# Third layer of a graph network: one gathered tile in 64 fetched row by row from SyncE's queue

## Chip, cores and metric

The kernel runs on one core of one Trainium2 chip. The metric is the device time in microseconds of one execution. Engines are named TensorE (PE), VectorE (DVE), ScalarE (ACT), GpSimd (POOL) and SyncE (SP); PEld is TensorE's weight load, and a q behind an engine's name means its instruction queue.

## What is computed

Four message-passing layers over 12,500 nodes with 64 features and 400,000 edges sorted by destination. Each layer normalises x, clips it at zero to h, and adds the layer's result to x. The third layer, which the change touches, is:

```python
h = jnp.concatenate([x[row], edge_attr], axis=1)
h = jax.nn.relu(h @ W1 + b1)
h = h @ W2 + b2
agg = scatter_mean(h, col, x.shape[0])
g = jnp.concatenate([x, agg], axis=1)
g = jax.nn.relu(g @ W3 + b3)
return g @ W4 + b4
```

Layer one takes a maximum over edges, layer two is two mean aggregations, layer four a plain sum over edges (`segment_sum(feat[src], dst)`).

## The kernel before

**Tiles and slots.** The 400,000 edges make 3,125 tiles of 128 edges. Four tiles (SLOT) make a slot; there are 782 slots (EVEN) in the third layer. Sixteen slots (CYCLE) make a cycle of the code: cycle 0 is written apart, cycles 1 to 47 are what `cycles` (L359) unrolls and loops over, and 14 slots are left (CYCLES = 48). The product x @ W1's upper part for all nodes is made beforehand and stored in HBM as `r_table`, one row of 128 floats (512 B) a node, so that an edge needs one row of it and its own attributes.

**One slot of the third layer**, for slot n, buffer s = n mod 4:
- SyncE loads the attributes (`even_attributes`, L580), one DMA of 64 KB, once the product of slot n-4 is done (semaphore l2_pre).
- GpSimd (`even_gathers`, L731) waits for ScalarE's indices and issues four indirect DMAs, one a tile, 128 rows of 512 B each, into `rows[:, s, k]`.
- TensorE (`pre2`, L2093) multiplies the attributes by w_e into one of two PSUM banks, once slot n-2 is joined.
- VectorE (`join2`, L1550) waits for the rows, then for the product, and adds them into `act`: the join, L1555.
- ScalarE (`relu2`, L899) takes the relu and then writes the indices of slot n+4 into `idx` (L763).
- TensorE (`sum_even`, L2150, matmuls L2156) multiplies with the one-hots two slots later; VectorE adds that to the accumulator one slot later still (`add_even`, L1644, L1653) and makes the one-hots of slot n+1 (L1193).

**What shares the loop.** From cycle 6 on, the units of the fourth layer run between: in 14 of 16 slots TensorE multiplies strips of an adjacency matrix by the finished nodes (`node_unit`, L2174, L2178). SyncE loads each strip of 448 KB (`strip`, L596, issued at L604) into one of two buffers, two slots behind its place in the cycle, once the unit before in that buffer is done (l3_unit). VectorE totals each unit (L1685, L1693) and does the work of the finished nodes (L1707 to L1736).

**What sets the order.** Every engine's queue is in program order: in a slot SyncE issues its attribute load, then its strip; VectorE its join, the adding up of slot n-3 and the one-hots, then a unit's total, then node work. Nothing overtakes a waiting instruction. Rows of r_table are read by GpSimd's gathers alone. A register for an address is filled by a load from SBUF (`values_load_multi_w_load_instructions`), as VectorE does for the block of a slot (L1645) and TensorE's queue does in layer one (L1941).

```python
pool.wait_ge(S("l2_idx"), i * SLOTS + (s + 1))
...
sp.wait_ge(S("l2_pre"), n + (1 - SLOTS))
...
dve.wait_ge(S(f"l2_rows{s}"), i * (16 * SLOT) + 16 * SLOT)
dve.wait_ge(S("l2_pre"), n + 1)
```

Of the kernel before, what the change touches and what calls it, by code (L numbers as in the profile page):

```python
# [22 lines left out]
F32 = mybir.dt.float32  # L23
# [9 lines left out]
PART = 128  # L33
# [71 lines left out]
TAIL_UNITS = BLOCKS - UNITS  # L105
TAIL_STATIC = TAIL_UNITS - 6 * STRIPS
DONE_TILE = SLOT * (CYCLE + LAG - 2)
NEAR_EARLY = 34
# [6 lines left out]
def gnn_kernel(nc, A, out):  # L115
    ctx = ExitStack()
    with ctx:
# [3 lines left out]
        def dram(name, shape, dt=F32):  # L121
# [9 lines left out]
        FINISHED = {"tail_normed": ("group_rows", GROUP_BATCHES), "tail_top": ("map_done", MAP_BATCHES), "tail_rest": ("map_rel", 2), "tail_mid": ("map_src", 2),  # L131
                    "z_top": ("q_staged", CHUNKS), "z_mid": ("group_done", GROUP_BATCHES), "z_rest": ("l0_h", CHUNKS)}

# [8 lines left out]
        def earlier(name):  # L142
            return FINISHED[name][1]
# [23 lines left out]
        rel_st = sb("rel_st", [PART, STEP_COLS], I16)  # L167
        block_row = sb("block_row", [1, STEP_COLS], I16)
        tile_row = sb("tile_row", [PART, STEP_COLS], I16)
        last_row = sb("last_row", [PART, BLOCKS], I32)  # L170
# [167 lines left out]
        edges = big[:, 0:2 * EVEN_COLS].bitcast(I32).rearrange("p (k t) -> p k t", k=2)  # L338
        masks = tile_row[:, 0:4 * EVEN_COLS // SLOT].bitcast(F32).rearrange("p (k n) -> p k n", k=2)
        L3 = dict(sums=rows[:, 0, 0, :].rearrange("p (b f) -> p b f", b=2))  # L340

        def bad_groups(eng):

            eng.wait_ge(S("bad_known"), 1)
            _, (bad,) = nc.values_load_multi_w_load_instructions(bad_row[0:1, 0:1], engines=[eng.engine], min_val=0,
                                                                 max_val=GROUPS + PART * (EVEN + HALF_B))
            return bad

        block = ctx.enter_context(nc.Block())
# [8 lines left out]

        def cycles(eng, slot, node, unit, spans=((0, LOOPED),)):  # L359

            for j in range(CYCLE):
                slot(1, j)
                if j >= LAG:
                    node(0, j - LAG)
            with eng.Fori(NODE_FROM, DENSE_FROM) as c:
                for j in range(CYCLE):
                    slot(c, j)
                    node_at(node, c, j)
            for first, last in spans:
                with eng.Fori(first, last) as g:  # L370
                    with eng.Fori(0, SPAN // 2) as i:
                        for j in range(CYCLE):
                            slot(g * SPAN + i + DENSE_FROM, j)
                            unit(g, i, j, 0, first)
                            node_at(node, g * SPAN + i + DENSE_FROM, j)
                    for j in range(CYCLE):
                        slot(g * SPAN + (SPAN // 2 + DENSE_FROM), j)
                        unit(g, SPAN // 2, j, 1, first)
                        node_at(node, g * SPAN + (SPAN // 2 + DENSE_FROM), j)
                    with eng.Fori(SPAN // 2 + 1, SPAN) as i:  # L380
                        for j in range(CYCLE):
                            slot(g * SPAN + i + DENSE_FROM, j)
                            unit(g, i, j, 2, first)
                            node_at(node, g * SPAN + i + DENSE_FROM, j)
            for j in range(CYCLE):
                slot(CYCLES, j)
                unit(LOOPED, 0, j, 0, LOOPED)
                node_at(node, CYCLES, j)

        def unit_of(g, i, n, part):  # L390
# [28 lines left out]
        def _(sp):  # L419
# [153 lines left out]
            with sp.If(bad == 0):  # L573
# [33 lines left out]
                edge = FIRST_B[1] // SPAN_BLOCKS  # L607
                cycles(sp, slot, lambda p, j: None, strip, ((0, edge), (edge, LOOPED)))

# [41 lines left out]
        def _(pool):  # L651
# [71 lines left out]
            for c in range(CHUNKS):  # L723
                if c >= 2:
                    pool.wait_ge(S(f"l0_max{c % 2}"), c // 2 * (16 * CH))
                for g in range(c * CH, (c + 1) * CH):
# [3 lines left out]
                                                 ).then_inc(S(f"l0_max{c % 2}"), 16)  # L730
            def even_gathers(i, s):  # L731
                pool.wait_ge(S("l2_idx"), i * SLOTS + (s + 1))
                pool.sem_inc(S("pool_begun"), 1)
                for k in range(SLOT):
                    nc.gpsimd.indirect_dma_start(  # L735
# [298 lines left out]
        def _(dve):  # L1034
# [563 lines left out]
            with dve.If(bad == 0):  # L1598
# [68 lines left out]
                with dve.Fori(1, CYCLE // SLOTS) as i:  # L1667
                    for s in range(SLOTS):
                        join2(i * SLOTS + s, s, i)
                        gather_even(i * SLOTS + (s - 3), (s - 3) % SLOTS, i + (s - 3) // SLOTS)  # L1670

                def slot(c, j):
                    i, s = c * (CYCLE // SLOTS) + j // SLOTS, j % SLOTS
                    if not isinstance(c, int) or c * CYCLE + j < EVEN:
                        join2(c * CYCLE + j, s, i)
                    if not isinstance(c, int) or c * CYCLE + j - 3 < EVEN:
# [642 lines left out]
```

## Time and profile before

| what | value |
|---|---|
| median of 3 runs | 13,417.21 us (13,417.16 to 13,424.45) |
| profiled execution, whole | 13,417.2 us |
| its span | 13,415.4 us |
| granted TensorE clock, mean | 0.703 |
| busy share of the span: PE, PEld, DVE, ACT, POOL | 70%, 59%, 48%, 20%, 47% |
| first and last gather from r_table | 8,091.8 and 13,276.0 us |

The three runs and the profiled execution agree, so the profile's times can be set against the median directly. The third layer's loop is the stretch between the first and the last gather. Busy shares over the whole span mix it with the first two layers. A DMA's issue is not counted as busy time; it is seen in the timeline under SPq.

### The profile page before, as it was taken

Reading aid. Unit: us, or ns where it says so; the run is one execution under the profiler, and the core shown is the slowest. Engines: PE = TensorE matmul, PEld = TensorE weight load, DVE = VectorE, ACT = ScalarE, POOL = GpSimd, SP = SyncE. Lnnn points to the kernel's source line nnn. Section 1 sums busy time; section 2 is a strip of 40 time slices with the busy share of each in tenths; the row PEclk is TensorE's granted clock in tenths of the full one; section 3 lists DMA queues with packets and bytes.
Section 4 is the critical chain, followed back from the end, with each engine's and each line's share of the span. In section 5 each row is a group of like instructions: output and inputs, shape, how many; then the busy total and the mean of one; then the engine's idle time right before and its main releaser. Section 6 shows DMA issues by size and latency. Waiting matters only on the chain.

```text
span 13415.4 us, 226040 instructions
## 1 busy us (share of the span) xinstructions
PE 9350.5 (70%) x64328; PEld 7877.9 (59%) x64329; DVE 6379.3 (48%) x13543; ACT 2695.5 (20%) x6328; POOL 6311.0 (47%) x6640
## 2 busy tenths in 40 slices
PE   4555555556566666663999996677777777777778
PEld 3444444444444444443999995566666666666667
DVE  6555555555555655555112123344444444444445
ACT  1333333333333333331000001111111111111110
POOL 4555555555555555553000005555555555555553
PEclk5666666666666666666999995566667666766667
DMA  2333333333333333334999992133333333333335
GB/s 72 111 120 117 115 122 121 120 113 119 121 121 122 122 121 120 116 123 136 355 356 349 378 378 68 54 110 110 110 109 111 110 107 109 111 111 110 110 112 193
DMA packets 916677, 1942.30 MB, mean 145 GB/s; under 512 B 204803, under 2 KB 604641, under 8 KB 865763
## 3 DMA queue, kind: packets, MB, share of 16 engines
q1 hardware_dynamic: 676304, 1603.67, 34.1%
q0 software_dynamic: 213392, 325.18, 9.3%
q10 hardware_dynamic: 26626, 9.63, 0.3%
q8 instruction: 112, 1.84, 0.1%
q14 instruction: 243, 1.98, 0.0%
HBM read 1493.04 MB, written 444.79 MB: 144 GB/s over the span
## 4 chain that ended last, share of the span: by engine, by line
PE 44%; another core or an unknown queue 21%; issue 19%; DVE 10%; DVEq 3%; ACT 2%; DMA 1%; ACTq 0%; SPq 0%; POOLq 0%
PE ps L2079 12%; PE ps L1952 6%; PE ps L1994 5%; PE ps L2156 4%; PE ps L2178 4%; PE ps L2099 4%; PE ps L1973 3%; PE ps L1965 2%; PE ps L1982 2%; DVE oh L1193 2%; DVE oh_hot L1314 2%; DVE l_part L1685 1%; DVE big L1653 1%; DVEq L1645 1%
## 5 line engine op out<-in xcount | busy, mean ns | idle before, releaser
L677 POOL DMA_INDIRECT rows<-q_table,idx x3232 | 3056.4, 946 | 2596.7 <-ACT idx L807 1657.3
L735 POOL DMA_INDIRECT rows<-r_table,idx x3128 | 2964.8, 948 | 2228.3 <-ACT idx L763 1303.5
L824 ACT CAST xh<-ps 128x784 f32 (+1 forms) x1616 | 1338.6, 828 | 3423.9 <-remote 1838.0
L2156 PE MATMUL ps<-act,oh 128*128 128x128 f32 x6256 | 1417.1, 385 | 836.7 <-issue 420.2
L1555 DVE TENSOR_TENSOR act<-ps,rows 128x512 f32<-128x512 f32 x782 | 539.4, 690 | 2782.9 <-remote 2237.0
L2079 PE MATMUL ps<-big,ring 128*128 128x195 bf16 (+1 forms) x19208 | 1703.5, 248 | 183.2 <-remote 70.7
L2079 PEld LDWEIGHTS ps<-big,ring 128*128 128x128 bf16 x19208 | 1660.5, 98 | 202.3 <-remote 72.2
L2156 PEld LDWEIGHTS ps<-act,oh 128*128 128x128 f32 x6256 | 1179.6, 276 | 1019.8 <-issue 544.5
L2178 PE MATMUL ps<-big 128*128 (+1 forms) x8764 | 1261.6, 311 | 297.1 <-issue 269.6
L1314 DVE TENSOR_TENSOR oh_hot<-ps,codes 128x1568 bf16<-128x1568 f32 x809 | 1428.7, 1766 | 0.0
L2099 PE MATMUL ps<-w_e,ea 32*128 32x128 f32 x6256 | 1288.5, 355 | 199.0 <-issue 189.4
L1982 PE MATMUL ps<-ident,big 128*128 128x128 f32 x1616 | 482.9, 398 | 1345.5 <-issue 1035.4
L902 ACT ACTIVATE act<-act 128x512 f32<-128x512 f32 x782 | 492.4, 630 | 4585.1 <-DVE act L1555 3765.6
L2099 PEld LDWEIGHTS ps<-w_e,ea 32*128 32x128 f32 x6256 | 1069.0, 249 | 409.2 <-issue 391.7
L2178 PEld LDWEIGHTS ps<-big 128*128 128x128 bf16 x8764 | 1048.6, 126 | 443.1 <-issue 378.6
L1952 PE MATMUL ps<-big,ohT 128*128 x9708 | 1247.2, 226 | 27.3 <-issue 25.7
L1994 PE MATMUL ps<-oh_hot,oh_low 128*128 128x196 bf16 x6464 | 1174.0, 325 | 29.1 <-issue 23.5
L1952 PEld LDWEIGHTS ps<-big,ohT 128*128 128x128 bf16 x9708 | 975.4, 106 | 353.0 <-issue 67.7
L1314 DVE TENSOR_TENSOR oh_low<-ps,codes 128x1024 bf16<-128x1024 f32 x809 | 987.4, 1221 | 338.8 <-PE ps L1994 218.2
L1297 DVE TENSOR_TENSOR big<-ps,rows 128x256 f32<-128x256 f32 x808 | 339.9, 421 | 1664.9 <-remote 1605.4
L1965 PE MATMUL ps<-ident,big 128*128 128x128 f32 x1616 | 468.9, 387 | 926.5 <-ACT big L837 742.9
L1982 PEld LDWEIGHTS ps<-ident,big 128*128 128x128 f32 x1616 | 265.1, 205 | 1427.1 <-issue 1421.5
(309 smaller groups left out, 8113.8 us busy)
## 6 DMA issues: line engine op xcount, KB each, us to landing
ring<-adjacency SPq DMA_DIRECT2D x196, 1792.0 KB
big<-adjacency SPq DMA_DIRECT2D x626, 448.0 KB, 7.8
ring<-adjacency SPq DMA_DIRECT2D x196, 1344.0 KB
adjacency<-xh SPq DMA_DIRECT2D x202, 896.0 KB
adjacency<-xh SPq DMA_DIRECT2D x202, 672.0 KB
rel_row<-step_rel SPq DMA_DIRECT2D x405, 256.0 KB
scan_table<-big SPq DMA_DIRECT2D x404, 256.0 KB
rows<-q_table,idx POOLq DMA_INDIRECT x3232
```

The source lines that it names most:

```text
L677: nc.gpsimd.indirect_dma_start(out=rows0[:, s, k, :], out_offset=None, in_=q_table, in_offset=bass.IndirectOffsetOnAxis(idx[:, s, k:k + 1] ...
L735: nc.gpsimd.indirect_dma_start(out=rows[:, s, k, :], out_offset=None, in_=r_table, in_offset=bass.IndirectOffsetOnAxis(idx[:, s, k:k + 1], ...
L824: nc.scalar.copy(adj_out[:, bass.ds(b % 2, 1), :, at:at + HALF_G * GROUP].rearrange("p o h (g j) -> p g (o h) j", j=GROUP), built[:, :, 0: ...
L1314: return vec.tensor_tensor(one_hots[:, (s + 1) % 2, :, :], ps[:, 3, at:at + width].unsqueeze(1).to_broadcast([PART, SLOT_G, width]), codes ...
L1952: ins = mm(ps[:, 0, k * D:(k + 1) * D], L0E["ohT"][:, s % 2, k * PART:(k + 1) * PART], p_split[:, bass.ds(got[k], 1), piece, :].rearrange( ...
L1965: ins = nc.tensor.transpose(ps[:, 1, j * PART:(j + 1) * PART], L0E["joined"][:, s % 2, j * PART:(j + 1) * PART], ident[:, :])
L1982: ins = nc.tensor.transpose(ps[:, 1, PAIRS_E + j * PART:PAIRS_E + (j + 1) * PART], L0E["scan"][:, s % 2, j * PART:(j + 1) * PART], ident[: ...
L1994: ins = mm(ps[:, 4 + g // 2, at:at + HOT], ADJ["oh_low"][:, s % 2, g, :], ADJ["oh_hot"][:, s % 2, g, :], start=True, stop=True)
L2079: ins = mm(ps[:, k // 2, 0:3 * width], RING["adj"][:, k // 2, source, :], t[:, source, :, :].rearrange("p k f -> p (k f)"), start=source = ...
L2099: ins = mm(ps[:, s % 2, k * HID:(k + 1) * HID], L2E["ea"][:, s, k, :], w_e[:, :], start=True, stop=True)
L2156: ins = mm(ps[:, 4 + s % 2, 0:HID], L2E["oh"][:, s, k, :], L2E["act"][:, s, k, :], start=k == 0, stop=k == SLOT - 1)
L2178: ins = mm(ps[:, 2 + k, o * 3 * D:(o + 1) * 3 * D], strip[:, o, h, :], NODE["pieces"][:, bass.ds(group * SRC_G + h, 1), :].rearrange("p o ...
```

## The change

In cycles 1 to 47 the last tile of the cycle (tile 63 of its 64, the fourth of slot 15) is no longer gathered by GpSimd. SyncE loads the 128 source ids of that tile from a table in HBM into SBUF at slot 4, and then fetches the rows one by one: for each, a register is filled with the id and a DMA of one row of 512 B is issued from r_table into one partition of a new buffer. The rows are shared out as `SP_ROWS` has it: eight or nine in each of the slots 5 to 15 (94 rows) and 34 in slots 0 to 3 of the next cycle. They come behind the attribute load and the strip of the slot in SyncE's queue. Ahead of the first, SyncE waits for the list, and for the join of the cycle before (one buffer). VectorE's join of slot 15 waits for 128 landings and is cut in two. Cycle 0 and the 14 slots at the end stay as they were. The buffers lie in the free part of a tile that is there already (`maps`), and the two semaphores are old ones that are used again.

```diff
+FETCH_J = CYCLE - 1
+FETCH_TILE = FETCH_J * SLOT + SLOT - 1
+FETCH_SP = PART
+SP_FROM = 5
+SP_ROWS = (9, 9, 8, 8, 0) + (9, 9, 9, 9, 9, 9, 8, 8, 8, 8, 8)
...
+        def fetch_list(eng, c, first, count, name):
+            eng.dma_start(fetch_ids[:, first:first + count], A["tile_table"][bass.ds(c * (CYCLE * SLOT) + FETCH_TILE, 1), first:first + count]
+                          ).then_inc(S(name), 16)
+
+        def fetch_rows(eng, first, count):
+            _, nodes = nc.values_load_multi_w_load_instructions(
+                fetch_ids[:, first:first + count], engines=[eng.engine], min_val=0, max_val=NODES - 1,
+                skip_runtime_bounds_check_because="a source of an edge is a node")
+            for k in range(count):
+                eng.dma_start(fetched[first + k:first + k + 1, :], r_table[bass.ds(nodes[k], 1), :]).then_inc(S("fetched"), 16)
...
+                def fetch(c, j):
+                    if j < SP_FROM - 1:
+                        if not isinstance(c, int) or c > 1:
+                            fetch_rows(sp, FETCH_SP + sum(SP_ROWS[:j]) - sum(SP_ROWS[:SP_FROM]), SP_ROWS[j])
+                    elif not isinstance(c, int) or c < CYCLES:
+                        if j == SP_FROM - 1:
+                            fetch_list(sp, c, 0, FETCH_SP, "fetch_sp")
+                        else:
+                            if j == SP_FROM:
+                                sp.wait_ge(S("fetch_sp"), earlier("fetch_sp") + c * 16)
+                                sp.wait_ge(S("l2_joined"), c * CYCLE)
+                                sp.sem_inc(S("pool_begun"), 1)
+                            fetch_rows(sp, sum(SP_ROWS[SP_FROM:j]), SP_ROWS[j])
+                cycles(sp, slot, lambda p, j: None, strip, ((0, edge), (edge, LOOPED)), fetch)
...
-                with pool.Fori(0, EVEN // SLOTS) as i:
+                with pool.Fori(0, CYCLE // SLOTS) as i:
                     for s in range(SLOTS):
                         even_gathers(i, s)
-                for s in range(EVEN % SLOTS):
-                    even_gathers(EVEN // SLOTS, s)
+                with pool.Fori(1, CYCLES) as c:
+                    for j in range(CYCLE):
+                        even_gathers(c * (CYCLE // SLOTS) + j // SLOTS, j % SLOTS, SLOT - 1 if j == FETCH_J else SLOT)
+                for j in range(LEFT):
+                    even_gathers(CYCLES * (CYCLE // SLOTS) + j // SLOTS, j % SLOTS)
...
+                def join_even(c, j):
+                    n, s = c * CYCLE + j, j % SLOTS
+                    here = isinstance(c, int) and c == CYCLES or j != FETCH_J
...
+                    dve.wait_ge(S("l2_pre"), n + 1)
+                    if not here:
+                        dve.wait_ge(S("fetched"), earlier("fetched") + c * (16 * PART))
+                        vec.tensor_tensor(L2E["act"][:, s, SLOT - 1, :], ps[:, s % 2, (SLOT - 1) * HID:], fetched, ALU.add)
+                    some = SLOT if here else SLOT - 1
+                    vec.tensor_tensor(L2E["act"][:, s, 0:some, :].rearrange("p k f -> p (k f)"), ps[:, s % 2, 0:some * HID],
+                                      rows[:, s, 0:some, :].rearrange("p k f -> p (k f)"), ALU.add).then_inc(S("l2_joined"), 1)
```

`cycles` gets one more argument, `after(c, j)`, which it calls at the end of each slot; SyncE's queue passes `fetch`, the others nothing.

## Rows read from the trace of the kernel before

**Rows 1.** The page: the span; GpSimd's gathers (busy us, mean ns, idle before).

```profile
span 13415.4 us, 226040 instructions
...
L735 POOL DMA_INDIRECT rows<-r_table,idx x3128 | 2964.8, 948 | 2228.3 <-ACT idx L763 1303.5
```

**Rows 2.** Windows: PE, PEld, DVE, ACT, POOL busy (instructions), PEclk, DMA share, GB/s.

```profile
8400.00:8500.00 100.00, 59.03 (x255) 51.81 (x254) 33.15 (x119) 11.81 (x34) 58.42 (x62) 0.53 0.18 51
12000.00:12100.00 100.00, 74.82 (x446) 64.83 (x445) 45.78 (x151) 12.36 (x36) 56.67 (x60) 0.73 0.39 114
```

**Rows 3.** Groups of VectorE, 9000 to 13200 us: the joins.

```profile
L1555 DVE TENSOR_TENSOR act<-ps,rows 128x512 f32<-128x512 f32 x628 | 433.3, 690 | 2189.1 <-remote 1747.1 <-PE ps L2099 261.7 <-issue 174.7
```

**Rows 4.** Waits of GpSimd, 9500 to 13000 us (us in total, times, longest).

```profile
POOL rows L735 <- ACT idx L763: 902.7, 241, 5.1
POOL rows L735 <- issue: 612.0, 1854, 2.4
```

**Rows 5.** Timeline before cycle 6 (start, us, what, idle before and releaser).

```profile
8426.81 0.69 DVE L1555 TENSOR_TENSOR act<-ps,rows 128x512 f32<-128x512 f32 x1 [9.91 <-remote]
...
8436.31 0.69 DVE L1555 TENSOR_TENSOR act<-ps,rows 128x512 f32<-128x512 f32 x1 [2.01 <-PE ps L2099]
...
8442.15 2.07 PE L2099 MATMUL ps<-w_e,ea 32*128 32x128 f32 x8
...
8449.53 0.94 POOL L735 DMA_INDIRECT rows<-r_table,idx  x1 [0.30 <-issue]
8453.37 0.69 DVE L1555 TENSOR_TENSOR act<-ps,rows 128x512 f32<-128x512 f32 x1 [15.02 <-remote]
```

**Rows 6.** Timeline of a pair of joins beside the units.

```profile
11016.34 0.94 POOL L735 DMA_INDIRECT rows<-r_table,idx  x1 [0.31 <-issue]
11018.30 0.69 DVE L1555 TENSOR_TENSOR act<-ps,rows 128x512 f32<-128x512 f32 x1 [7.01 <-issue]
11018.44 0.32 SPq L584 DMA_DIRECT2D ea<-edge_attr_T  x1
...
11020.54 0.94 POOL L735 DMA_INDIRECT rows<-r_table,idx  x1 [3.25 <-ACT idx L763]
...
11021.18 0.69 DVE L1555 TENSOR_TENSOR act<-ps,rows 128x512 f32<-128x512 f32 x1
```

**Rows 7.** Timeline after the last gather.

```profile
13281.28 0.69 DVE L1555 TENSOR_TENSOR act<-ps,rows 128x512 f32<-128x512 f32 x1 [0.45 <-PE ps L2099]
...
13284.60 0.69 DVE L1555 TENSOR_TENSOR act<-ps,rows 128x512 f32<-128x512 f32 x1 [0.55 <-PE ps L2099]
```

**Rows 8.** Waits of SyncE's queue, 9000 to 13200 us.

```profile
SPq L604 <- remote: 1621.8, 224, 13.7
SPq L584 <- remote: 807.4, 165, 13.0
SPq L604 <- PE ps L2178: 375.5, 121, 10.1
SPq L584 <- PE ps L2099: 338.4, 155, 11.8
```

**Rows 9.** Line L584 on SyncE's queue (ns: least, median, most).

```profile
L584 SPq FUSED_REGOPS  x525: 52/60/60, 9504.7 to 12999.5; - x175
L584 SPq MOVE ea<-edge_attr_T x525: 15/29/38, 9504.8 to 12999.6; - x175
```

**Rows 10.** Timeline of SyncE's queue at the start: two DMAs of one row.

```profile
31.99 0.45 SPq L440 DMA_DIRECT2D w_r<-L_gnn_b  x1
...
35.45 0.25 SPq L448 DMA_DIRECT2D b_agg<-L_gnn_b  x1
```

**Rows 11.** Line L1941, register loads of four on TensorE's queue (ns: least, median, most).

```profile
L1941 PEldq TENSOR_LOAD <-block_row x809: 10/988/4012, 316.1 to 6131.3; - x162
```

**Rows 12.** Line L345, SyncE's load of one register (ns).

```profile
L345 SPq TENSOR_LOAD <-bad_row x1: 627/627/627, 6167.5 to 6167.5; - x1
```

**Rows 13.** The page, DMA issues: KB each, us from issue to landing.

```profile
small<-scan_table SPq DMA_DIRECT2D x1, 32.0 KB, 2.8
```

More of the change, by code:

```diff
@@ L131, in gnn_kernel @@
         FINISHED = {"tail_normed": ("group_rows", GROUP_BATCHES), "tail_top": ("map_done", MAP_BATCHES), "tail_rest": ("map_rel", 2), "tail_mid": ("map_src", 2),
-                    "z_top": ("q_staged", CHUNKS), "z_mid": ("group_done", GROUP_BATCHES), "z_rest": ("l0_h", CHUNKS)}
+                    "z_top": ("q_staged", CHUNKS), "z_mid": ("group_done", GROUP_BATCHES), "z_rest": ("l0_h", CHUNKS),
+                    "fetch_sp": ("grains_loaded", 16), "fetched": ("steps_stored", 32)}
         def S(name):
@@ L167, in gnn_kernel @@
         rel_st = sb("rel_st", [PART, STEP_COLS], I16)
-        block_row = sb("block_row", [1, STEP_COLS], I16)
-        tile_row = sb("tile_row", [PART, STEP_COLS], I16)
+        maps = sb("maps", [PART, 2 * STEP_COLS], I16)
+        block_row, tile_row = maps[0:1, 0:STEP_COLS], maps[:, STEP_COLS:]
         last_row = sb("last_row", [PART, BLOCKS], I32)
@@ L339, in gnn_kernel @@
         masks = tile_row[:, 0:4 * EVEN_COLS // SLOT].bitcast(F32).rearrange("p (k n) -> p k n", k=2)
+        fetch_at = EVEN_COLS // SLOT + 2 * PART
+        fetch_ids = maps[0:1, EVEN_COLS // SLOT:fetch_at].bitcast(I32)
+        fetched = maps[:, fetch_at:fetch_at + 2 * HID].bitcast(F32)
         L3 = dict(sums=rows[:, 0, 0, :].rearrange("p (b f) -> p b f", b=2))
@@ L357, in node_at, with cycles @@
                 node(c - 2, j + LAG)
-        def cycles(eng, slot, node, unit, spans=((0, LOOPED),)):
+        def cycles(eng, slot, node, unit, spans=((0, LOOPED),), after=lambda c, j: None):
             for j in range(CYCLE):
@@ L364, in cycles @@
                     node(0, j - LAG)
+                after(1, j)
             with eng.Fori(NODE_FROM, DENSE_FROM) as c:
@@ L368, in cycles @@
                     node_at(node, c, j)
+                    after(c, j)
             for first, last in spans:
@@ L375, in cycles @@
                             node_at(node, g * SPAN + i + DENSE_FROM, j)
+                            after(g * SPAN + i + DENSE_FROM, j)
                     for j in range(CYCLE):
@@ L379, in cycles @@
                         node_at(node, g * SPAN + (SPAN // 2 + DENSE_FROM), j)
+                        after(g * SPAN + (SPAN // 2 + DENSE_FROM), j)
                     with eng.Fori(SPAN // 2 + 1, SPAN) as i:
@@ L384, in cycles @@
                             node_at(node, g * SPAN + i + DENSE_FROM, j)
+                            after(g * SPAN + i + DENSE_FROM, j)
             for j in range(CYCLE):
@@ L388, in cycles @@
                 node_at(node, CYCLES, j)
+                after(CYCLES, j)
         def unit_of(g, i, n, part):
@@ L607, in _ @@
                 edge = FIRST_B[1] // SPAN_BLOCKS
-                cycles(sp, slot, lambda p, j: None, strip, ((0, edge), (edge, LOOPED)))
+                def fetch(c, j):
[12 more added lines that the diff above has]
+                cycles(sp, slot, lambda p, j: None, strip, ((0, edge), (edge, LOOPED)), fetch)
                 sp.wait_ge(S("l2_added"), 2 * EVEN)
@@ L730, in _, with even_gathers @@
                                                  ).then_inc(S(f"l0_max{c % 2}"), 16)
-            def even_gathers(i, s):
+            def even_gathers(i, s, count=SLOT):
                 pool.wait_ge(S("l2_idx"), i * SLOTS + (s + 1))
                 pool.sem_inc(S("pool_begun"), 1)
-                for k in range(SLOT):
+                for k in range(count):
                     nc.gpsimd.indirect_dma_start(
@@ L1670, in _ @@
                         gather_even(i * SLOTS + (s - 3), (s - 3) % SLOTS, i + (s - 3) // SLOTS)
+                def join_even(c, j):
+                    n, s = c * CYCLE + j, j % SLOTS
+                    here = isinstance(c, int) and c == CYCLES or j != FETCH_J
+                    count = 16 * SLOT * (j // SLOTS + 1)
+                    if s != FETCH_J % SLOTS:
+                        dve.wait_ge(S(f"l2_rows{s}"), c * (16 * CYCLE) + count)
+                    else:
+                        dve.wait_ge(S(f"l2_rows{s}"), c * (16 * CYCLE - 16) + (count + (16 if here else 0)))
+                    dve.wait_ge(S("l2_pre"), n + 1)
[5 more added lines that the diff above has]
+                                      rows[:, s, 0:some, :].rearrange("p k f -> p (k f)"), ALU.add).then_inc(S("l2_joined"), 1)
                 def slot(c, j):
@@ L1674, in slot @@
                     if not isinstance(c, int) or c * CYCLE + j < EVEN:
-                        join2(c * CYCLE + j, s, i)
+                        join_even(c, j)
                     if not isinstance(c, int) or c * CYCLE + j - 3 < EVEN:
```

## The prediction

> **What bounds the kernel now.** I read the page first: the profiled execution spans 13,415.4 us and took 13,417.2 us in all, which is the median of the three runs (13,417.21), so sums made against it need no shift. The change touches the third layer alone, the part in which GpSimd gathers rows of r_table, about 5,190 us of the span (its 3,128 gathers are busy 2,964.8 us and have 2,228.3 us of idle time before them [rows 1]). In the view by windows the reader is to see that two stretches of 100 us hold 62 and 60 gathers, although in the later one TensorE runs 446 matmuls instead of 255 [rows 2]: adding the units of the next layer to TensorE hardly moved the rate. VectorE's 628 joins in 4,200 us give 6.69 us a slot [rows 3], so 107.0 us for a cycle of 16 slots, and VectorE is idle before them. GpSimd is not full either: a gather goes out every 0.94 + 0.30 = 1.25 us (a slot 5.0 us), with a pause of 902.7/241 = 3.7 us for ScalarE's indices after some eight gathers [rows 4].
>
> The timeline says how the two hang together. A join needs the gathered rows and TensorE's attribute product. The join at 8453.37 had waited 15.0 us; its rows had been gathered at the start of the burst, as the indices run four slots ahead, and TensorE's last product group began at 8442.15; it started 2.9 us after GpSimd's last gather of a burst ended (8449.53 + 0.94) [rows 5]. The same is seen at 11018.30, 1.0 us after the last gather of a burst of eight (11016.34 + 0.94) [rows 6]. When the gathers have ended altogether, joins follow one another every 3.3 us (13281.28, 13284.60) [rows 7]. So a burst of gathers holds back the product's release, a pause lets two to four joins through, and these give the indices of the next burst. GpSimd's burst is the pacemaker, in a loop through join, relu and indices. I read this from times that coincide; nothing in the trace names the mechanism.
>
> **What goes.** Cycles 1 to 47 issue 63 gathers instead of 64: 47 gathers fewer. At the pitch of 1.25 us that is 47 x 1.25 = 59 us; if each gather stands for its share of the cycle (107.0/64 = 1.67 us), 79 us. I take 1.25, since a pause remains for every burst. Below nothing: if the gathers don't pace, it is worth 0. The Trainium skill (SBUF — State Buffer, Who interferes with whom) says that only the port pair shared by VectorE and GpSimd causes contention, and TensorE shares none with them. By that rule gathers could not hold back TensorE, the trace's coincidence would have another cause, and this term would be nothing instead of 59 us; the trace leans against it, without proof.
>
> **What VectorE gets.** The join of slot 15 is cut in two, with one more wait: at most one more operation of 0.69 us [rows 3], 47 x 0.69 = 32 us if nothing hid it. VectorE is idle for 2,189 us of this stretch before its joins [rows 3], so I take nothing here; without that cover it would be 32 us.
>
> **What SyncE gets.** Before, it is free most of the time: its waits sum to 1621.8 + 807.4 + 375.5 + 338.4 = 3,143 of 4,200 us [rows 8], which leaves 1.68 us of work a slot, 26.9 us a cycle. The change adds per cycle one list load, 15 register loads and 128 one-row DMAs, each with address work.
> - One row: the address work before an issue is 0.06 + 0.03 us [rows 9], with gaps of some 0.05 us between instructions, and a DMA of one row took 0.25 us issued behind another such one, 0.45 us behind bigger ones [rows 10]. I take 0.44 us, since rows here follow rows: 128 x 0.44 = 56.3 us. Bounds 0.34 (no gaps) and 0.64: 43.5 and 82 us.
> - Register loads: one register took SyncE 0.63 us [rows 12], four took TensorE's queue 0.99 us [rows 11], so 0.12 us for each further one: 15 x 0.63 + 113 x 0.12 = 23.0 us. Bounds: 9.4 us if a load costs the same however many registers it fills, 128 x 0.25 = 32 us if it goes by the register.
> - The list load: 0.5 us.
> Sum 26.9 + 56.3 + 23.0 + 0.5 = 106.7 us a cycle, bounds 80 and 141, against a cycle of 107.0. SyncE goes from a quarter used to full. It has nothing left with which to catch up.
>
> **The new wait.** SyncE is four slots ahead by its own count, but its wait for slot (c+1, 3) is for the product of slot (c, 15): the reader sees its attribute load at 11018.44 let go together with the join at 11018.30 [rows 6]. The last eight rows of the tile are issued behind that wait, and the join of (c, 15) needs them. So each cycle this join comes late by one slot of SyncE's work, 1.68 + 0.63 + 7 x 0.12 + 8 x 0.44 = 6.7 us, plus the landing. The nearest small load landed 2.8 us after its issue [rows 13]: 9.5 us together. If the join is the second of a pair, SyncE has also the slot before to do, 6.7 us, less the 2.9 us that lie between two joins of a pair (11018.30, 11021.18 [rows 6]): 13.3 us. The Trainium skill (DMA: Bandwidth & Descriptors, Anatomy of one DMA) puts a DMA's fixed cost at about 2.0 us, most of it the wait for the write to be confirmed; with that the join would be 0.8 us less late. Behind the waiting join stand on VectorE the adding up of slot n-3, the one-hots of slot n+1, the unit's total and the node work; on them wait ScalarE (relu, indices), through it GpSimd, and TensorE for its two buffers.
>
> What is lost of 9.5 to 13.3 us? Normally the pair is followed by eight gathers (10 us) and a pause of 3.3 us before the next [rows 6]. Now the join of slot 14 gives four gathers, GpSimd then rests some 8 to 11 us instead of 3.3, and TensorE works freely in the rest, so that more joins than two follow at once and the next burst is longer, as from 8426.81 to 8436.31, where four joins went through [rows 5]. Bounds: nothing lost if this catches up wholly, 13.3 us if not at all. I take one slot, 6.7 us, half of the upper bound: catching up needs SyncE to run attributes, strips and the next rows faster than its average, and it has no spare time. The strips have only two buffers, and stand in SyncE's queue behind nine rows.
>
> **Sum.** 47 x (6.7 - 1.25) = 256 us: 13,417.2 + 256 = 13,673 us.
>
> **Rivals.**
> - A, the forecast: a slot lost in each cycle, SyncE just full. 13,673, own range 13,480 to 13,830 (2.6 to 10 us lost a cycle). Chance 0.37.
> - B, SyncE becomes the bound: decides once its work is over 107.0 + 5.4 = 112.4 us a cycle, so from some 0.49 us a row. At 124 us, half way to the upper bound, 47 x (124 - 107) + 256 = 1,055 us: 14,472; at 141 us over 15,000. For it: 0.45 us for one of the two rows; against it: the row nearest in kind took 0.25 us. Chance 0.15.
> - C, faster: the late join is absorbed, because rows are cheap (0.34 us, loads 9.4 us: SyncE at 80 of 107 us), the eight rows need 3.4 us plus 2.8, and TensorE uses GpSimd's rest. Then the gain of the gathers stands: 59 to 79 us, 13,338 to 13,358. It decides where less than 1.25 us of the lateness is left in a cycle. For it: rows are landed long before a join and GpSimd's queue is ahead by up to four slots, so the loop has slack. Chance 0.28.
> - D, they cancel: 0.7 to 1.8 us lost a cycle, 13,391 to 13,443. Chance 0.15.
> - E, the change takes gathers away but these paced nothing: 47 x 6.7 = 315 us, 13,732. That is what the skill's rule on ports (SBUF — State Buffer) comes to. Chance 0.05.
>
> What a measurement of this kernel can tell from no change is about 0.2%, 27 us. Faster C 0.28, same D 0.15, slower A, B and E 0.57. The range runs from 13,350, within C, to 13,950, past A and into B; some 0.14 of B and a little of C are left out.
>
> **What would show it.** In the changed kernel's profile: SyncE's waits in 9000 to 13200 should fall from 3,143 us to a few hundred; one row should take SyncE about 0.44 us from issue to issue; joins of a cycle should show one long wait for the fetched rows, and GpSimd one rest of 8 to 11 us a cycle; joins in 4,200 us should fall from 628 to some 598; layers one and two should be unchanged. I am wrong if SyncE still waits over 1,000 us (C), or if it never waits (B), or if the join of slot 15 starts right after TensorE's product although the rows were issued behind it.

## The result, and the profile after

The changed kernel took 14,964.78 us (median of 8 runs, 14,937.54 to 14,979.58), the kernel before on the same chip 13,421.42 us (8 runs, 13,415.12 to 13,442.23): a ratio of 1.1147, 95% interval 1.1135 to 1.1159, so 1,543 us more. Forecast were 13,673 us and a range up to 13,950. The side was right, the size was not. The profiled execution took 14,981.1 us.

**The page.** The span, the chain that ended last (shares by engine, then by line), and the gathers from r_table.

```profile
span 14979.3 us, 244911 instructions
...
PE 32%; SPq 26%; issue 23%; another core or an unknown queue 11%; DVE 4%; ACT 2%; DMA 1%; ACTq 0%; DVEq 0%; POOL 0%; POOLq 0%
SPq L367 14%; PE ps L2138 11%; SPq L363 7%; PE ps L2011 5%; PE ps L2053 5%; PE ps L2032 3%; SPq L610 2%; PE ps L2237 2%; SPq L630 2%; PE ps L2024 2%; PE ps L2041 2%; DVE oh_hot L1357 1%; PE ps L2215 1%; PE ps L2158 1%
...
L775 POOL DMA_INDIRECT rows<-r_table,idx x3081 | 2925.4, 950 | 3822.6 <-ACT idx L806 2981.1
```

SyncE's queue (SPq) is now a quarter of the chain, by its row DMAs (L367) and its register loads (L363). The 47 gathers are gone (3,128 to 3,081, [rows 1]) and GpSimd's idle time before its gathers rose from 2,228 to 3,823 us.

**Waits of SyncE's queue**, 9000 to 13200 us (us in total, times, longest):

```profile
SPq L630 <- PE ps L2237: 219.7, 39, 11.0
SPq L630 <- remote: 131.0, 18, 11.7
SPq L610 <- PE ps L2158: 22.8, 8, 4.3
SPq L610 <- remote: 5.8, 2, 2.9
```

They sum to 379 us against 3,143 in [rows 8]. **VectorE's joins** in the same stretch, first from the groups, then its two largest waits, then GpSimd's largest:

```profile
L1728 DVE TENSOR_TENSOR act<-ps,rows 128x384 f32<-128x384 f32 (+1 forms) x479 | 326.8, 682 | 1975.3 <-PE ps L2158 1319.3 <-remote 564.6 <-issue 90.6
```

```profile
DVE act L1728 <- PE ps L2158: 1319.3, 263, 8.3
DVE act L1726 <- DMA maps<-r_table: 704.0, 30, 25.8
```

```profile
POOL rows L775 <- ACT idx L806: 1909.9, 377, 25.2
```

There are 479 joins where there were 628 [rows 3]: 8.77 us a slot, 140.3 us a cycle against 107.0. The cycle grew by 33.3 us, and 47 x 33.3 = 1,565 us is what the profiled execution lost (14,981.1 less 13,417.2). The layers before are as they were: the first gather from r_table starts at 8,095.7 us, before at 8,091.8. TensorE's granted clock between 9000 and 12600 fell from 0.69 to 0.59, and its busy share from 75% to 63%; e2 below, whose joins wait for no row, has 0.60. The 30 joins that need fetched rows (L1726) waited 704.0/30 = 23.5 us each, and GpSimd rested as long.

**Timeline of one such join** (start, length, engine, line, what; x9 is nine DMAs in a row, the length runs from the first's start to the last's end).

```profile
10967.04 0.69 DVE L1728 TENSOR_TENSOR act<-ps,rows 128x512 f32<-128x512 f32 x1 [2.57 <-PE ps L2158]
10970.20 1.15 PE L2158 MATMUL ps<-w_e,ea 32*128 32x128 f32 x8
10970.45 6.69 SPq L367 DMA_DIRECT2D maps<-r_table  x9
10973.06 0.94 POOL L775 DMA_INDIRECT rows<-r_table,idx  x1 [0.30 <-issue]
10980.02 3.56 SPq L367 DMA_DIRECT2D maps<-r_table  x9
10985.99 3.17 SPq L367 DMA_DIRECT2D maps<-r_table  x8
10991.75 3.19 SPq L367 DMA_DIRECT2D maps<-r_table  x8
10995.90 0.29 DVE L1726 TENSOR_TENSOR act<-ps,maps 128x128 f32<-128x128 f32 x1 [24.79 <-DMA maps<-r_table]
10998.21 0.97 POOL L775 DMA_INDIRECT rows<-r_table,idx  x1 [24.21 <-ACT idx L806]
```

The product for the join was done at 10971.4, and GpSimd's last gather at 10974.0. Of the four groups of rows of slots 0 to 3 of the next cycle (9, 9, 8, 8) the first had only begun (10970.45). SyncE did four slots of its work while everything else stood, and the join came 1 us after the last of them (10991.75 + 3.19 = 10994.94). I had expected one or two slots: SyncE was to be four slots ahead and held only by its wait for the product. It is nowhere ahead.

**Timeline of SyncE's rows beside GpSimd's gathers**, one cycle later (of each burst of gathers the first or last row stands).

```profile
11021.31 8.70 SPq L367 DMA_DIRECT2D maps<-r_table  x9
11025.45 0.94 POOL L775 DMA_INDIRECT rows<-r_table,idx  x1 [0.30 <-issue]
11030.49 0.95 POOL L775 DMA_INDIRECT rows<-r_table,idx  x1 [4.09 <-ACT idx L806]
11033.55 8.62 SPq L367 DMA_DIRECT2D maps<-r_table  x9
11039.29 0.94 POOL L775 DMA_INDIRECT rows<-r_table,idx  x1 [0.30 <-issue]
11044.29 0.94 POOL L775 DMA_INDIRECT rows<-r_table,idx  x1 [4.05 <-ACT idx L806]
11045.73 4.45 SPq L367 DMA_DIRECT2D maps<-r_table  x9
11048.03 0.95 POOL L775 DMA_INDIRECT rows<-r_table,idx  x1 [0.30 <-issue]
...
11112.77 0.95 POOL L775 DMA_INDIRECT rows<-r_table,idx  x1 [0.30 <-issue]
11119.78 3.56 SPq L367 DMA_DIRECT2D maps<-r_table  x9
```

The same nine DMAs take 8.6 to 8.7 us where most of the time lies in a burst of eight gathers (the second of them runs from 11030.49 to 11040.2), 4.45 us beside a burst of four, and 3.56 us when GpSimd rests. In between stand groups that lie only partly in a burst, and the length does not follow the overlap strictly: the first of the two long ones ran on for 3.6 us after its burst. One row is (3.56 - 0.23)/8 = 0.42 us in the rest, near my 0.44, and (8.62 - 0.23)/8 = 1.05 us in the mean of the other, with 0.23 us for the last DMA itself. The view of the two source lines (ns: least, median, most) shows the median and hides this:

```profile
L367 SPq DMA_DIRECT2D maps<-r_table x3835: 2/228/1391, 9000.2 to 13199.2; - x192
L363 SPq TENSOR_LOAD <-maps x449: 11/1857/2106, 9006.8 to 13193.1; - x150
```

### The profile page after: what moved, and what is told of

It is laid out like the page before. It is cut to its first block, busy times and chain, and to the rows that moved or that the text cites. A ratio compares the mean times of both kernels' runs of the same rounds, so it can differ in the third digit from the quotient of the medians.

```text
span 14979.3 us, 244911 instructions
## 1 busy us (share of the span) xinstructions
PE 9693.7 (65%) x64328; PEld 8180.6 (55%) x64329; DVE 6385.0 (43%) x13590; ACT 2694.3 (18%) x6328; POOL 6281.0 (42%) x6593
## 4 chain that ended last, share of the span: by engine, by line
PE 32%; SPq 26%; issue 23%; another core or an unknown queue 11%; DVE 4%; ACT 2%; DMA 1%; ACTq 0%; DVEq 0%; POOL 0%; POOLq 0%
SPq L367 14%; PE ps L2138 11%; SPq L363 7%; PE ps L2011 5%; PE ps L2053 5%; PE ps L2032 3%; SPq L610 2%; PE ps L2237 2%; SPq L630 2%; PE ps L2024 2%; PE ps L2041 2%; DVE oh_hot L1357 1%; PE ps L2215 1%; PE ps L2158 1%
## 5 line engine op out<-in xcount | busy, mean ns | idle before, releaser
L775 POOL DMA_INDIRECT rows<-r_table,idx x3081 | 2925.4, 950 | 3822.6 <-ACT idx L806 2981.1
L2215 PE MATMUL ps<-act,oh 128*128 128x128 f32 x6256 | 1449.8, 400 | 1339.3 <-DVE big L1696 1170.4
L2215 PEld LDWEIGHTS ps<-act,oh 128*128 128x128 f32 x6256 | 1226.7, 290 | 1516.3 <-DVE big L1696 1172.7
L2237 PE MATMUL ps<-big 128*128 (+1 forms) x8764 | 1375.6, 338 | 958.7 <-DMA big<-adjacency 854.9
L2237 PEld LDWEIGHTS ps<-big 128*128 128x128 bf16 x8764 | 1124.6, 135 | 1146.4 <-issue 747.6
L2158 PE MATMUL ps<-w_e,ea 32*128 32x128 f32 x6256 | 1408.7, 387 | 249.8 <-DMA ea<-edge_attr_T 156.9
L2158 PEld LDWEIGHTS ps<-w_e,ea 32*128 32x128 f32 x6256 | 1193.5, 279 | 466.5 <-issue 436.8
```

The lines of the kernel that those rows point to most:

```text
L775: nc.gpsimd.indirect_dma_start(out=rows[:, s, k, :], out_offset=None, in_=r_table, in_offset=bass.IndirectOffsetOnAxis(idx[:, s, k:k + 1], ...
L2158: ins = mm(ps[:, s % 2, k * HID:(k + 1) * HID], L2E["ea"][:, s, k, :], w_e[:, :], start=True, stop=True)
L2215: ins = mm(ps[:, 4 + s % 2, 0:HID], L2E["oh"][:, s, k, :], L2E["act"][:, s, k, :], start=k == 0, stop=k == SLOT - 1)
L2237: ins = mm(ps[:, 2 + k, o * 3 * D:(o + 1) * 3 * D], strip[:, o, h, :], NODE["pieces"][:, bass.ds(group * SRC_G + h, 1), :].rearrange("p o ...
```

## The experiments

They ran on four chips (e1 to e4, e5 to e8, e9 to e11, e12), on which the kernel before takes 13,205 to 13,222 us, so each time is compared by its ratio to the kernel before on the same chip. 1% is 132 us there, or 2.8 us for each of the 47 cycles. The kernel before was profiled only in the execution of 13,417 us, so the 107.0 us of its cycle are about 1.5% long for these chips. Cycles are 3,600 us divided by the joins between 9000 and 12600, times 16.

Two theories stood at the start. **Work**: SyncE's new work is more than a cycle, and the loop runs at its speed. **Wait**: the work fits, and it is the late join of slot 15 that costs.

**e1_no_fetch**: the 47 gathers left out, nobody fetches the tile; the join stays cut in two.

```diff
-cycles(sp, slot, lambda p, j: None, strip, ((0, edge), (edge, LOOPED)), fetch)
+cycles(sp, slot, lambda p, j: None, strip, ((0, edge), (edge, LOOPED)))
-dve.wait_ge(S("fetched"), earlier("fetched") + c * (16 * PART))
-vec.tensor_tensor(..., ps[...], fetched, ALU.add)
+vec.tensor_tensor(..., ps[...], rows[:, s, SLOT - 1, :], ALU.add)
```

> GpSimd's 47 gathers are left out and nothing stands in for them: the fourth tile of slot 15 is joined with the rows left in the buffer four slots before, and SyncE's queue is that of the kernel before. Theory (GpSimd's gathers pace the third layer): 59 to 79 us faster than before, 13,342 to 13,362 us. Rival (gathers pace nothing, TensorE does): within 15 us of before, 13,421 us.

Measured 13,132.91 us, ratio 0.9944 (0.9931 to 0.9958): 72.5 us less, 1.54 us a gather, a cycle of 104.2 us. The interval is 55 to 91 us, so a gather less is worth something, and the term of 59 to 79 us holds.

```profile
L1727 DVE TENSOR_TENSOR act<-ps,rows 128x512 f32<-128x512 f32 (+1 forms) x553 | 376.6, 681 | 1720.3 <-remote 1346.0 <-PE ps L2157 230.1 <-issue 141.8
```

**e2_no_wait**: all of SyncE's work, but the join doesn't wait for it.

```diff
-sp.wait_ge(S("l2_joined"), c * CYCLE)
+sp.wait_ge(S("fetched"), earlier("fetched") + (c - 1) * (16 * PART))
-dve.wait_ge(S("fetched"), earlier("fetched") + c * (16 * PART))
-vec.tensor_tensor(..., ps[...], fetched, ALU.add)
+vec.tensor_tensor(..., ps[...], rows[:, s, SLOT - 1, :], ALU.add)
```

> SyncE issues all list loads, register loads and 128 rows a cycle as in the change, but VectorE does not wait for them: the fourth tile of slot 15 is joined with stale rows. Theory (SyncE's queue is full, 127 us of work in a cycle that took 140): most of the loss stays, 14,300 to 14,900 us. Rival (the late join of slot 15, 23.5 us of wait a cycle, is the loss): the loss goes, 13,340 to 13,500 us.

Measured 14,244.03 us, ratio 1.0795 (1.0779 to 1.0812). Its waits of SyncE's queue, 9000 to 13000 us, are all of these:

```profile
SPq L645 <- DMA maps<-tile_table: 3.7, 3, 1.5
SPq L610 <- remote: 0.7, 1, 0.7
```

Its joins, 9000 to 12600 us:

```profile
L1728 DVE TENSOR_TENSOR act<-ps,rows 128x512 f32<-128x512 f32 x449 | 306.4, 682 | 2143.9 <-PE ps L2158 1629.3 <-remote 423.4 <-issue 91.1
```

SyncE waits 4 us in 4,000: it is full, at 449 joins in 3,600 us, or 128.3 us a cycle, and paces the loop with nobody waiting for the rows. That is the larger part of the loss: 1.0795 - 0.9944 = 8.5 points. Wait alone is out. How it reaches TensorE is seen in TensorE's waits, 9000 to 13000 us:

```profile
PE ps L2237 <- DMA big<-adjacency: 1183.4, 309, 21.1
```

The strips, which stand behind the rows in SyncE's queue, come late.

**e3_fixed_rows**: the row DMAs and the wait kept, but fixed addresses, no register loads and no address work.

```diff
-_, nodes = nc.values_load_multi_w_load_instructions(...)
-eng.dma_start(fetched[...], r_table[bass.ds(nodes[k], 1), :])
+eng.dma_start(fetched[...], r_table[(first + k) * 97:(first + k) * 97 + 1, :])
```

> As the change, join's wait kept, but each row DMA has a fixed address: no register loads (24 us a cycle in the profile after) and no address instructions, 128 row DMAs a cycle as before. It fetches wrong rows. Theory (the number of instructions and loads fills SyncE): SyncE's work falls to 70 or 75 us a cycle, the time to 13,400 to 13,650 us, the late join being what is left. Rival (the DMAs themselves, or their landings, are the cost): over 14,300 us.

Measured 13,403.22 us, ratio 1.0156 (1.0141 to 1.0172). SyncE waits again for 1,146 us of 4,000, and VectorE's wait for the rows, 9000 to 13000 us, is

```profile
DVE act L1723 <- DMA maps<-r_table: 310.0, 36, 12.1
```

8.6 us a join: near the 9.5 us that I worked out for a SyncE with time to spare. In the change it is 23.5 us, because SyncE is late by itself.

**e4_loads_only**: list and register loads, no row DMAs, and no wait for them (as in e1, the join takes the rows left in the buffer).

```diff
-for k in range(count):
-    eng.dma_start(fetched[...], r_table[bass.ds(nodes[k], 1), :])
```

> The list load and the 15 register loads a cycle stay, the 128 row DMAs go; the fourth tile of slot 15 is joined with stale rows. Theory (work of SyncE adds up, 27 + 24 us a cycle is far under 107): 13,340 to 13,400 us, as without any fetch. Rival (register loads hold up SyncE's attribute loads and strips enough by themselves): over 13,600 us.

Measured 13,138.74 us, ratio 0.9949 (0.9934 to 0.9964). This one tells nothing of the loads: its trace has no register load on SyncE's queue, since nothing used the registers and they were dropped from the program. It is e1 with a list load, and as fast as e1.

What made SyncE's work 128 us where I had 107? The timeline above points at GpSimd, so the next two take the gathers away.

**e5_no_gathers**: on e1, with GpSimd's gathers of cycles 1 to 47 left out, and with them VectorE's waits for the rows.

```diff
-with pool.Fori(1, CYCLES) as c:
-    for j in range(CYCLE):
-        even_gathers(...)
```

> In cycles 1 to 47 GpSimd issues no gather in the third layer and VectorE doesn't wait for rows; nothing fetches the tile either (stale rows are added). Everything else is as before: attributes, one-hots, joins, relu, indices, products. Theory (GpSimd's bursts of gathers hold back the other engines and so pace the layer): joins go at the rate seen once the gathers are over, about 3.3 to 4 us a slot in place of 6.7, so some 2,000 us less: a ratio of 0.83 to 0.88 to the kernel before. Rival (TensorE's products and the relu chain pace the layer, and the gathers lie beside it): within 200 us of before, 0.985 to 1.0.

Measured 10,994.75 us, ratio 0.8325 (0.8311 to 0.8339): 2,216 us less. Its joins, 9000 to 11000 us:

```profile
L1722 DVE TENSOR_TENSOR act<-ps,rows 128x512 f32<-128x512 f32 x502 | 341.8, 681 | 287.4 <-PE ps L2152 166.0 <-issue 74.3 <-remote 43.6
```

The last of these joins is at 10,866 us, so they take 3.72 us a slot (e1: 6.51), and VectorE is idle before them for a seventh of the time instead of half. Part of that is TensorE's clock. With e1's line first and e5's second (9000 to 10000 us: PE, PEld, DVE, ACT, POOL busy, PEclk, DMA share, GB/s):

```profile
9000.00:10000.00 1000.00, 770.07 (x4467) 664.40 (x4465) 451.04 (x1504) 120.03 (x345) 575.04 (x606) 0.68 0.41 112
```

```profile
9000.00:10000.00 1000.00, 945.82 (x7951) 859.29 (x7949) 799.46 (x2690) 214.37 (x616) 0.00 (x0) 0.95 0.46 129
```

With the gathers gone TensorE is busy almost without a pause, its granted clock is 0.95, near the upper level (2.4 GHz), instead of 0.68, and one and the same matmul of the aggregation takes 300 ns instead of 375. So the 2,216 us hold what the gathers took and what the clock gave back, and this run doesn't divide them. Nor does it say whether the gathers slow the others, or GpSimd's own turn in the loop takes the time, or the rows land late; the next kernel answers the first, for one queue. Against the last speaks the trace of the kernel before: the rows of the joins at 11018.30 and 11021.18 [rows 6] had been gathered in the burst that ended at 11003.4, and GpSimd's DMA queue moved nothing from 11005 to 11009.

**e6_no_gathers_rows**: e2 with the same gathers left out, by the same edit.

```diff
-with pool.Fori(1, CYCLES) as c:
-    for j in range(CYCLE):
-        even_gathers(...)
-dve.wait_ge(S(f"l2_rows{s}"), ...)
+if isinstance(c, int) and c == CYCLES:
+    dve.wait_ge(S(f"l2_rows{s}"), 16 * CYCLE + count)
```

> As e5_no_gathers, but SyncE does all of its new work: list, register loads, 128 row DMAs a cycle with addresses from registers; nobody waits for them. Theory (the steps of 0.7 us in SyncE's queue come from GpSimd's running gathers): the steps vanish, a row takes 0.41 us, SyncE's work is 27 + 53 + 25 = 95 to 105 us a cycle, and the kernel takes 0.95 to 1.0 of before, with SyncE the bound. Rival (SyncE's own register DMAs cost 0.6 us a row whatever GpSimd does): the cycle stays at 128 us and the ratio at 1.08, as in e2_no_wait.

Measured 13,065.33 us, ratio 0.9889 (0.9871 to 0.9906). SyncE is the bound here as well (46.5 us of waits in 3,600), so the time shows its work: 557 joins in 3,600 us are 103.4 us a cycle, 102 without the waits. Its joins, 9000 to 12600 us:

```profile
L1723 DVE TENSOR_TENSOR act<-ps,rows 128x512 f32<-128x512 f32 (+1 forms) x557 | 380.1, 682 | 1832.5 <-PE ps L2153 1759.1 <-issue 73.1
```

And the row DMAs, with e2's line first and e6's second (9000 to 12600 us; ns: least, median, most):

```profile
L367 SPq DMA_DIRECT2D maps<-r_table x3591: 2/228/1047, 9001.6 to 12598.3; - x200
```

```profile
L367 SPq DMA_DIRECT2D maps<-r_table x4451: 224/228/284, 9002.7 to 12599.9; - x194
```

The median is the same and the tail is gone. SyncE's instructions are the same in both kernels; GpSimd's gathers cost its queue 128.3 - 102 = 26 us a cycle. In the records of single instructions this time comes as steps of about 0.7 us from one instruction of SyncE's queue to the next: e2 has 645 idle gaps of 0.65 to 0.75 us between 9000 and 12600, e6 none. From one row's DMA to the next within a group it is 0.545 us in the mean in e2 and 0.424 us in e6, which makes 15 of the 26 us over 128 rows. The register loads have no part in it, 23.1 us a cycle in e2 and 25.0 in e6. The granted clock of TensorE is low in both (0.60 and 0.66), so it isn't what sets them apart.

**e7_early_rows**: the change with all rows issued in slots 5 to 15.

```diff
-SP_ROWS = (9, 9, 8, 8, 0) + (9, 9, 9, 9, 9, 9, 8, 8, 8, 8, 8)
+SP_ROWS = (0, 0, 0, 0, 0) + (12, 12, 12, 12, 12, 12, 12, 11, 11, 11, 11)
```

> The change with all 128 rows issued in slots 5 to 15 (twelve or eleven a slot), none in slots 0 to 3 of the next cycle. The join of slot 15 still waits for them, but none is behind SyncE's wait for the product of that same slot. Theory (two thirds of the loss is SyncE's work, one third the circular wait of the last eight rows... each cycle): the ratio falls from 1.115 to near 1.08, as without a wait. Rival 1 (any wait for the rows costs the same, as SyncE is late wherever they stand): 1.11. Rival 2 (the work costs nothing once nobody waits behind it): near 1.0.

Measured 14,193.72 us, ratio 1.0744 (1.0726 to 1.0762), 127.7 us a cycle. With the wait in place but no row behind slot 15's product, the loss is at most that of e2, and no join waits for a fetched row. What the wait cost, 1.1147 - 1.0795 = 3.5 points, went with the place of the last 34 rows. The comparison isn't quite clean, and e7 is even 0.5 points below e2: it has 11 register loads a cycle instead of 15, which take 15 us instead of 23 (see the register loads below), and SyncE waits 271 us of 3,600, so it is full in slots 5 to 15 and not over the whole cycle.

**e8_half_tile**: SyncE fetches partitions 64 to 127, GpSimd gathers the rest with one DMA of 64 rows, and the join is cut in three.

```diff
-FETCH_SP = PART
-SP_ROWS = (9, 9, 8, 8, 0) + (9, 9, 9, 9, 9, 9, 8, 8, 8, 8, 8)
+FETCH_SP = PART // 2
+SP_ROWS = (0, 0, 0, 0, 0) + (6, 6, 6, 6, 6, 6, 6, 6, 6, 5, 5)
...
+if half:
+    nc.gpsimd.indirect_dma_start(out=rows[0:FETCH_SP, s, count, :], ...)
```

> SyncE fetches only partitions 64 to 127 of the tile (64 rows a cycle, five or six a slot, all in slots 5 to 15), and GpSimd gathers partitions 0 to 63 with one indirect DMA of 64 rows; VectorE cuts the join in three. Theory (SyncE's cycle of 128 us is 27 + 101 us of fetching, which halves): SyncE at some 70 to 78 us a cycle, with waits of over 1,000 us in 4,000, so not the bound, and no late join: 0.995 to 1.01, the lower end if a gather of 64 rows costs GpSimd less than one of 128. Rival (row DMAs cost the loop in another way than through SyncE's time, DMA engines or TensorE for instance): half of the loss, near 1.05.

Measured 13,373.26 us, ratio 1.0127 (1.011 to 1.0144). Above what the theory gave; the groups of GpSimd, 9000 to 13000 us, show one reason to expect no gain:

```profile
L775 POOL DMA_INDIRECT rows<-r_table,idx x2310 | 2194.7, 950 | 1760.4 <-ACT idx L810 1074.5 <-issue 685.9
L779 POOL DMA_INDIRECT rows<-r_table,idx x36 | 32.6, 905 | 11.0 <-issue 11.0
```

A gather of 64 rows keeps GpSimd 0.91 us, one of 128 rows 0.95.

**e9_fixed_no_wait** and **e10_fixed_early** take the two halves of e3 apart: fixed addresses with e2's edit, and fixed addresses with e7's.

```diff
-eng.dma_start(fetched[...], r_table[bass.ds(nodes[k], 1), :])
+eng.dma_start(fetched[...], r_table[(first + k) * 97:(first + k) * 97 + 1, :])
```

with, in e9 alone,

```diff
-dve.wait_ge(S("fetched"), earlier("fetched") + c * (16 * PART))
```

and, in e10 alone,

```diff
+SP_ROWS = (0, 0, 0, 0, 0) + (12, 12, 12, 12, 12, 12, 12, 11, 11, 11, 11)
```

> e3_fixed_rows without the wait: SyncE issues the 128 row DMAs a cycle with fixed addresses (no list read, no register loads, no address work, the same nine or eight a slot), and no join waits for them (the join adds the stale rows in its own buffer, so the tile's rows are wrong). Theory (e3's 1.0156 against e1's 0.9944, 280 us or 6.0 us a cycle, is the late join of slot 15 and nothing else, since SyncE still waits over 1,100 us of 4,000): the ratio falls to 0.994 to 0.998. Rival (SyncE's DMAs hold up the loop although it isn't full, by making attributes and strips late or in another way): it stays at 1.005 to 1.016.

> The fixed-address rows of e3_fixed_rows (wrong rows, no list read, no loads), all issued in slots 5 to 15 with twelve or eleven a slot, and the join of slot 15 waits for them as in the change. Theory (the wait costs nothing where no row stands behind SyncE's wait for that slot's product): 0.994 to 1.000, the kernel before less the 47 gathers. Rival (a wait for SyncE's rows costs 6 us a cycle wherever they are issued): 1.015, as e3_fixed_rows.

Measured 13,273.72 us, ratio 1.0043 (1.003 to 1.0057), and 13,256.68 us, ratio 1.0027 (1.0017 to 1.0037). So e3's wait cost 1.0156 - 1.0043 = 1.1 points, 3.2 us a cycle, and nothing where the rows stood early (the intervals of e9 and e10 overlap). My expectation that the rest would vanish missed: 128 plain row DMAs a cycle cost 1.0043 - 0.9944 = 1.0 point, 2.8 us a cycle, though SyncE waits 980 us of 4,000.

**e11_half_only**: e8 without its gather of 64 rows (the join is still cut in three).

```diff
-even_gathers(..., SLOT - 1 if j == FETCH_J else SLOT, j == FETCH_J)
+even_gathers(..., SLOT - 1 if j == FETCH_J else SLOT)
```

> e8_half_tile without the gather of 64 rows: SyncE fetches partitions 64 to 127 through registers, and partitions 0 to 63 of the tile keep stale rows (left out). Theory (that gather of 64 rows took GpSimd 0.91 us where one of 128 takes 0.95, so it costs the loop what a whole one does, 72 us): e8's 1.0127 less 0.0055 = 1.007. The rest over e1's 0.9944, 1.3% or 3.6 us a cycle, is what half of the fetching costs though SyncE isn't full. Rival (64 rows of fetching through SyncE cost nothing and the partial gather all of e8's loss): 0.995.

Measured 13,372.66 us, ratio 1.0115 (1.01 to 1.0131). I had expected 1.007. The two intervals overlap, so the price of that gather isn't measured, but it was not the loss of e8. The loss is 64 rows of fetching, with at most 0.1 point for the third part of the join (0.28 us in 47 cycles).

**e12_half_even**: e11's number of rows spread over all slots, no join waiting, and the join cut in two again.

```diff
+SP_ROWS = (5, 5, 5, 4, 0) + (4, 4, 4, 4, 4, 4, 4, 4, 4, 4, 5)
```

> e11_half_only with its 64 rows a cycle spread over all slots (five or four in each but the one of the list) and no join waiting for them; the tile's rows are stale in all partitions. Theory (e11's 1.0115 comes from the eleven slots 5 to 15, in which SyncE has 1.7 + 0.9 + 6 x 0.6 = 6.2 us of work in a slot of 6.6 and the five others are nearly free, so SyncE is full there though not over the cycle): spread evenly, a slot has 1.7 + 0.8 + 4 x 0.6 = 4.9 us, and the ratio falls to 0.994 to 1.002. Rival (what row DMAs cost the loop goes by their number, wherever they stand): 1.008 to 1.013, as e11.

Measured 13,278.15 us, ratio 1.0052 (1.0038 to 1.0066), between both. TensorE's wait for strips, 9000 to 12600 us, falls in the same order in these runs: 1,070.7 us in e2, 435.1 in e11, 200.5 in e12, 18.8 in e1. So 0.6 of e11's 1.7 points over e1 went when the rows were spread out of eleven crowded slots. That this is the strips, late behind the rows, is the nearest reading and not shown alone: e12 also drops the join's wait (e11's trace has no join held by a row's DMA) and one operation of 0.28 us, and its granted clock is 0.68 against 0.66. The other 1.1 points stay. In e9, 1.0 point is left over e1 too, with almost no strip late (4.5 us) and e1's clock of 0.69. By which way the fetching reaches the loop there stays open.

None of the complete versions (e7, e8) beats the kernel before. Even the plain rows of e9 and e10, whose addresses are fixed and which can't do the job, cost more than the 0.56 points that a gather less gives.

## Why the prediction was wrong

**The step that failed** is "What SyncE gets", which ends in 106.7 us a cycle against a cycle of 107.0. Measured is 128.3 (e2, at full SyncE and nobody waiting). That is 8.5 of the 11.5 points; the rest of the loss is the new wait, longer than forecast.

- *Its prices were those of a quiet queue.* Row 0.42 us against 0.44, and the sum 102 us (e6) against 106.7: as prices of SyncE's instructions without the gathers they were good. Beside them a row took 0.545 us in the mean (e2), inside the bound of 0.64, and the attribute loads, strips and steps between groups some 35 us (what is left of 128.3) instead of 26.9. The prices came from the start of the kernel and from durations of single instructions [rows 9, 10], where no gathers run beside them or where the time between instructions isn't in the row. Beside GpSimd's bursts the same work takes 26 us more. I had read that bursts hold back TensorE's release and did not ask whether they hold back SyncE's queue too.
- *Register loads* were put at 23.0 us a cycle and took 23.1 (e2): right in the sum, but not by the rule of 0.63 + 0.12 for each further register. What decides is where the list of ids begins. In e6 a load that begins at a multiple of four ids (0, 36, 112, 120) takes 0.72 us in the median for eight registers and 0.92 to 0.95 for nine; any other takes 1.86 for eight and 2.07 for nine. In e7 twelve registers from a multiple of four take 0.94 us, eleven from 84 take 1.37, and eleven from 95, 106 and 117 take 2.46. The Trainium skill (Runtime: NRT & Kernel Launch, Instruction fetch mechanics) gives about 200 ns a register for a TENSOR_LOAD; by that rule, the traces agree only where the load begins elsewhere (1.86/8 = 0.23 us), and not where it begins at a multiple of four (0.94/12 = 0.08 us).
- *Rival B* named what happened (SyncE the bound) and its point, 112.4 us a cycle, rightly, with a chance of 0.15 and most of its times outside the range. At 128.3 its formula gives 47 x (128.3 - 107) + 256 = 1,257, so 14,674 us. Of the remaining 290 us the wait is 157 (472 against the 315 in the formula). Most of the others come from the formula's base: it takes 128.3 - 107 = 21.3 us, across two chips, where e2 and e1 on one chip lie 128.3 - 104.2 = 24.1 us apart, 47 x 2.8 = 132 us more.
- *The new wait.* The 3.5 points are 472 us of 13,421, 10.0 us a cycle, where I took 6.7; inside the bound of 13.3, but not by the mechanism: I had the last eight rows behind the wait, and it was all 34, in four groups. The landing was shorter than the 2.8 us of the sum and than the 2.0 us set beside it: the join started 1.0 us after the last row's DMA had been issued. With a SyncE that has time, the join waits 8.6 us (e3) and 3.2 us of it are lost, as two thirds are caught up. With a full SyncE it waits 23.5 us.
- *The gathers* gave back 72.5 us (e1), inside 59 to 79. The Trainium skill (SBUF — State Buffer, Who interferes with whom) says that only the port pair that VectorE and GpSimd share causes contention. By that rule SyncE's work a cycle would be the same with the gathers and without them; it is 128 us (e2) and 102 us (e6), so the runs don't agree. What is slower is the step from one instruction to the next, in a queue that isn't one of the pair.
- *VectorE's extra operation* at nothing: not tested alone. e1 has it and still gained 72.5 us.
- *Signs named ahead.* SyncE's waits fell to a few hundred us, and a long wait for fetched rows appeared, as said. The first two layers were unchanged, as said. The joins were to be 598 and were 479; GpSimd's rest was to be 8 to 11 us and was 24.

Parts of the 1,543 us, by the ratios: gathers -0.6 points (-75 us), SyncE's work +8.5 (1,142 us), the late join +3.5 (472 us).

## What to carry to other kernels

Price an instruction in the company that it will have. A duration from a quiet stretch is a lower bound where GpSimd issues gathers beside it: the same nine DMAs took 3.6 or 8.7 us. Where registers are filled from a list, let each load begin at a multiple of four ids: twelve registers then took 0.94 us, where eleven from elsewhere took 2.46. Before work is moved to an idle queue, compare its sum at the disturbed price with the cycle, and look at what stands behind it in that queue (here the strips). Rows that a consumer waits for must be issued ahead of any wait on that consumer's own slot: that alone was 3.5 points here.

## What the runs showed of the hardware

- GpSimd's gathers slow another engine's queue: SyncE's, by 26 us in a cycle of 128 (e2 against e6). For TensorE, whose late release I read from times that coincide, e5 fits it but doesn't prove it: with 3,008 gathers left out the kernel took 2,216 us less, 0.74 us for each, but TensorE's granted clock rose from 0.68 to 0.95 with it. How the gathers do it isn't settled by these runs.
- A DMA of 512 B with a register address occupied SyncE's queue for 0.42 us without gathers, 0.545 us in the mean of the loop beside them (e2), and 1.05 us in the mean of nine that lay mostly in a burst. So 128 of them cost 54 to 70 us of the queue, register loads not counted, against 1.25 us of GpSimd for one gather of the same rows.
- A register load from SBUF depends on where its list begins: eight registers took 0.72 us from a multiple of four ids and 1.86 from elsewhere (e6).
- GpSimd's time for a gather hardly depends on its rows: 0.91 us for 64, 0.95 for 128 (e8).
